# A gated two-layer Flamingo block on one core: rows sorted by expert ahead of the expert products, and the attention's V and probabilities as fp16 parts in three products

## The chip, the cores and the metric

The kernel runs on one core of a Trainium2 chip. The time is device microseconds (us) of one execution of the whole program, from x in device memory to the output in device memory. PE is the matrix engine (TensorE), DVE is VectorE, ACT is ScalarE, POOL is GpSimd, and SP is the engine that issues most transfers. SBUF is the on-chip memory of 128 partitions, and PSUM the accumulator memory into which PE writes.

## The reference, cut to what matters

```python
# x: (8, 224, 512)   ctx_1024: (8, 750, 512)   16 heads, head size 64 (layer 0) and 32 (layer 1)
x = x + tanh(g_xattn[0]) * L0_xattn(layernorm(x), ctx_1024, ctx_1024, mask0, ...)
x = x + tanh(g_ffn[0])   * L0_ffn(layernorm(x), ...)
x = x + tanh(g_xattn[1]) * L1_xattn(layernorm(x), ctx_1024, mask1, ...)
x = x + tanh(g_ffn[1])   * L1_ffn(layernorm(x), router_w, expert_weights)

# xattn: softmax(q k^T / sqrt(dh) + mask) v, then Wo and bo; 224 queries, 750 keys, per batch and head
# L0_ffn: its capacity is 8 // 16 = 0 tokens per head, so it is a layer norm with ln_g and ln_b
def L1_ffn(x, router_w, expert_weights):            # 8 experts of 512 x 512, the best 2 per row
    probs = softmax(x @ router_w.T)
    topk_vals, topk_idx = top_k(probs, 2)
    topk_w = topk_vals / (topk_vals.sum(-1, keepdims=True) + 1e-6)
    return sum over i in (0, 1) of (x @ expert_weights[topk_idx[i]] + topk_vals[i]) * topk_w[i]
```

## The kernel before

The program is a row of blocks in which each engine runs its own instruction list, with semaphores between them and a barrier at each block's end. Products of fp32 quality are made of fp16 parts: a value is split into a high and a low fp16 part (ACT writes the high part, DVE subtracts it to get the low one), and a product is high x high + high x low + low x high, three matmuls. Weights are scaled by WSCALE = 64.

**Attention.** Two layers, L0 (head size 64) and L1 (head size 32). Each runs one first block that prepares batch 0, a hardware loop of 7 blocks that does batch b's attention and then the projections (key, value and query jobs) of batch b + 1, and one last block. In a block the attention goes through 32 units (16 heads x 2 tiles of 112 queries) in software-pipelined steps. At step s, PE makes the scores of unit s (4 fp16 matmuls, L411 and L412), transposes the exponentials of unit s - 2 (6 fp32 transposes, L423, in two halves into the two banks of `ps_tr`), and does a share of the values product of a group of heads that was finished earlier (L437, function `values`): 3 fp32 matmuls per step. A group is 2 heads in L0 and 4 in L1, so that a head's output fills 64 or 32 of PE's 128 columns; `tile_position` puts the heads of a group beside each other. The values product starts 6 steps behind the scores in L0 and 10 in L1. DVE adds the mask and takes the row minimum of the scores (L764) and copies the second half of the transposes to `pt` (L776); ACT takes the exponential (L629) and copies the first half (L621). At the end of the block come normalising, the output product (L554 to L556), and the projection jobs, which go through a ring of 4 PSUM banks; a value job is 12 matmuls of 512 columns, and ACT copies its result to `v` as fp32 (L595).

**Expert layer.** The 8 x 224 = 1792 rows are 14 tiles of 128. The first block takes each tile through statistics, normalising, transposing (L1090), splitting (ACT L1135, DVE L1198) and the router's small matmuls (L1104), and puts one product of tile and expert 0 behind each. Then every tile is multiplied with all 8 experts, 2 per block, 14 x 8 = 112 products of 12 matmuls of 512 columns (`expert_product`, L1039 to L1041), and DVE adds each to `acc` with the row's weight for the expert, which is zero for six of the eight (L1244, L1249, L1323). The output is stored tile by tile behind the last expert.

## Time and profile before

| | |
|---|---|
| three runs | 2689.41, 2685.39, 2693.18 us, median 2689.41 |
| the profiled execution | 2685.01 us, its span in the trace 2683.3 us |
| mean granted PE clock | 0.97 of full |
| busy share of the span | PE 94%, DVE 57%, ACT 52%, POOL 12% |
| PE time by stage | attention and projections from 0 to 2349 us, expert layer from 2349 to 2683 us |

The busy share counts an engine as busy while an instruction runs on it, and PE's matmuls overlap in its pipeline. So the distance from one matmul's start to the next is what a matmul costs, and its own duration is longer.

### The profile page before, as it was taken

The page shows a single profiled execution, that of the slowest core. Times are in us where ns is not written, and L with a number is a line of the kernel's source. Part 1 is how long each engine was busy: PE and PEld are TensorE (multiplying, and loading weights), DVE is VectorE, ACT ScalarE, POOL GpSimd, SP SyncE. Part 2 cuts the span into 40 slices and gives each one's busy share as a digit, 9 for nine tenths or more (in the row PEclk, how much of TensorE's full clock was granted, in tenths as well). Part 3 has the DMA queues.
Part 4 walks back from the last instruction along what each step waited for, and adds up shares of the span by engine and source line. Part 5 has one row for each costly group of instructions (what it writes and reads, how often), then busy time and mean ns, then how long its engine had stood idle before and what let it go on. Part 6 is the DMA issues. An engine that isn't in the chain of part 4 may idle for free. (4 is left out here: it accounts for less than half of the span.)

```text
span 2683.3 us, 41831 instructions
## 1 busy us (share of the span) xinstructions
PE 2514.9 (94%) x16188; PEld 1678.6 (63%) x16188; DVE 1519.5 (57%) x3150; ACT 1383.8 (52%) x2874; POOL 335.1 (12%) x628
## 2 busy tenths in 40 slices
PE   6899999999999999999986999999999999989999
PEld 4576676766767667676664666666666666644444
DVE  6464555655546555465555756757567575655332
ACT  5554545545546454464544756757567575621000
POOL 2103003030030300302102010101101011020000
PEclk9899999999999999999997999999999999989999
DMA  6100010000100001001201110101101011020001
GB/s 168 45 24 31 15 47 21 24 30 15 47 21 24 31 15 47 17 6 47 77 1 51 48 54 0 53 7 47 53 0 53 4 50 44 9 88 32 32 0 55
DMA packets 46016, 96.01 MB, mean 36 GB/s; under 512 B 7728, under 2 KB 13872, under 8 KB 43848
## 3 DMA queue, kind: packets, MB, share of 16 engines
q1 hardware_dynamic: 40152, 92.60, 10.7%
q10 hardware_dynamic: 5744, 1.61, 0.3%
q8 instruction: 100, 1.64, 0.2%
q14 instruction: 20, 0.16, 0.0%
HBM read 70.90 MB, written 23.30 MB: 35 GB/s over the span
## 5 line engine op out<-in xcount | busy, mean ns | idle before, releaser
L764 DVE CUSTOM_DVE_ANT_0 L_slots<-ps_ring,L_negmask 112x750 f32<-112x750 f32 x512 | 480.1, 939 | 339.8 <-PE ps_ring L412 335.7
L629 ACT ACTIVATE L_slots<-L_slots,L_mins 112x750 f32<-112x750 f32 x512 | 471.1, 920 | 157.8 <-DVE L_mins L764 155.5
L423 PE MATMUL ps_tr<-ident,L_slots 112*125 112x112 f32 x3072 | 423.7, 274 | 2.1 <-ACT L_slots L629 2.0
L423 PEld LDWEIGHTS ps_tr<-ident,L_slots 112*125 112x125 f32 x3072 | 399.2, 189 | 35.9 <-issue 11.7
L411 PE MATMUL ps_ring<-L_k_parts,L_qhi 128*112 128x375 f16 x1024 | 354.6, 348 | 51.7 <-issue 31.0
L437 PE MATMUL ps_pv<-L_ptm,L_v 125*64 125x224 f32 (+1 forms) x3072 | 374.4, 365 | 0.1
L588 ACT ACTIVATE L_qhi<-L_q 64x224 f16<-64x224 f32 (+1 forms) x512 | 198.3, 387 | 311.7 <-DVE L_q L686 306.9
L412 PE MATMUL ps_ring<-L_k_parts,L_qlo 128*112 128x375 f16 x1024 | 336.9, 329 | 0.0
L621 ACT ACTIVATE L_ptm<-ps_tr 125x336 f32<-125x336 f32 x512 | 228.5, 446 | 192.8 <-PE ps_tr L423 191.0
L703 DVE SCALAR_TENSOR_TENSOR L_k_parts<-ps_ring,L_bk,L_k_parts 64x375 f16<-64x375 f32 x384 | 233.7, 609 | 153.1 <-ACT L_k_parts L609 147.7
L776 DVE COPY L_ptm<-ps_tr 125x336 f32<-125x336 f32 x512 | 257.4, 503 | 39.0 <-PE ps_tr L423 38.9
L609 ACT ACTIVATE L_k_parts<-ps_ring,L_bk 64x375 f16<-64x375 f32 x384 | 219.0, 570 | 102.7 <-PE ps_ring L510 92.2
L411 PEld LDWEIGHTS ps_ring<-L_k_parts,L_qhi 128*112 128x112 f16 x1024 | 134.3, 131 | 208.6 <-issue 126.2
L692 DVE TENSOR_TENSOR L_qlo<-L_q,L_qhi 64x224 f16<-64x224 f32 (+1 forms) x256 | 109.2, 426 | 211.9 <-ACT L_qhi L588 209.7
L437 PEld LDWEIGHTS ps_pv<-L_ptm,L_v 125*64 125x64 f32 (+1 forms) x3072 | 159.7, 122 | 79.6 <-issue 3.1
L947 POOL COPY L_qlo<-L_qlo 64x224 f16<-64x224 f16 (+1 forms) x256 | 104.0, 406 | 646.8 <-DVE L_xr L745 422.7
L1039 PE MATMUL ps_ring<-E_whi,E_xThi 128*128 128x512 f16 x448 | 173.0, 386 | 8.6 <-PEq L158 6.5
L884 POOL TENSOR_SCALAR L_rstd<-L_mv 112x1 f32<-112x1 f32 x64 | 14.8, 232 | 1270.0 <-DVE L_mv L719 1269.0
L1040 PE MATMUL ps_ring<-E_wlo,E_xThi 128*128 128x512 f16 x448 | 172.5, 385 | 0.0
L1041 PE MATMUL ps_ring<-E_whi,E_xTlo 128*128 128x512 f16 x448 | 172.4, 385 | 0.0
L508 PE MATMUL ps_ring<-L_ptm,arena 128*128 128x375 f16 x512 | 165.9, 324 | 6.5 <-issue 5.8
L509 PE MATMUL ps_ring<-L_ptm,arena 128*128 128x375 f16 x512 | 166.1, 324 | 0.0
(170 smaller groups left out, 3920.0 us busy)
## 6 DMA issues: line engine op xcount, KB each, us to landing
ctx_parts<-L_ptm SPq DMA_DIRECT2D x8, 1500.0 KB, 5.7
L_cT<-ctx_parts SPq DMA_DIRECT2D x8, 1500.0 KB, 9.3
L_k_parts<-in_ctx_dram SPq DMA_DIRECT2D x24, 448.0 KB
arena<-_ffn_expert_weights_dram SPq DMA_DIRECT2D x8, 1024.0 KB, 6.7
x_after<-L_xr SPq DMA_DIRECT2D x16, 448.0 KB, 3.1
L_mask_int<-in_mask_BxSxS_if_dram SPq DMA_DIRECT2D x8, 656.2 KB, 10.5
L_xq<-in_x_dram SPq DMA_DIRECT2D x8, 448.0 KB, 5.1
L_xr<-in_x_dram SPq DMA_DIRECT2D x8, 448.0 KB, 4.4
```

Source lines behind the costliest of these rows:

```text
L411: nc.tensor.matmul(o, q_hi, k, start=True, stop=False)
L412: last = nc.tensor.matmul(o, q_lo, k, start=False, stop=True)
L423: last = nc.tensor.transpose(ps_tr[0:MP, half, t * ST:(t + 1) * ST], slot(u)[:, m * MP:(m + 1) * MP], ident[0:ST, 0:ST])
L437: last = nc.tensor.matmul(ps_pv[b * DH:(b + 1) * DH, g % 2, 0:S], v[0:MP, m, h * DH:(h + 1) * DH], pt[:, g % 2, m, b, :], start=(m == 0), ...
L588: last = nc.scalar.activation(qhi[rows, j * G + g, :], q32[L.rows(g)[0], j % 2, :], ACT.Copy)
L609: last = nc.scalar.activation(k_parts[own, 2 * e + half, c * MC:(c + 1) * MC], o[own, 0:MC], ACT.Identity, bias=bk[own, e:e + 1])
L621: nc.scalar.activation(pt[:, g % 2, 0:3, head_of(u, G) % G, tile_of(u, G) * ST:(tile_of(u, G) + 1) * ST], ps_tr[0:MP, 0, 0:3 * ST].rearran ...
L629: nc.scalar.activation(slot(u), slot(u), ACT.Exp, bias=mins[:, u:u + 1], scale=-1.0, accum_out=sums[:, tile_of(u, G), head_of(u, G):head_o ...
L703: last = nc.vector.scalar_tensor_tensor(out=k[partner, :], in0=o[own, 0:MC], scalar=bk[own, e:e + 1], in1=k[own, :], op0=ALU.add, op1=ALU. ...
L764: nc.vector.tensor_tensor_reduce(out=slot(u).rearrange("p (c n) -> p c n", c=2), in0=ps_ring[0:ST, 2 * (u % 2):2 * (u % 2) + 2, 0:MC], in1 ...
L776: nc.vector.tensor_copy(pt[:, g % 2, 3:6, head_of(u, G) % G, tile_of(u, G) * ST:(tile_of(u, G) + 1) * ST], ps_tr[0:MP, 1, 0:3 * ST].rearra ...
L1039: nc.tensor.matmul(o, xT_hi[:, t, k, :], w_hi[:, e, k, :], start=(k == 0), stop=False)
```

## The change

**Attention.** `v` and `pt` keep their bytes but hold two fp16 parts each. ACT now copies both halves of the transposes as the high part (scaled by 64), and DVE makes both low parts with one operation each, reading the same PSUM bank and ACT's result. So DVE no longer copies a half, but waits for ACT twice per unit, and the two banks of `ps_tr` come free when DVE is done. The values product takes 9 fp16 matmuls per step in place of 3 fp32 ones, with the same tile positions and 224 columns each. A value job's result is split by ACT (high) and DVE (low), and its PSUM bank is freed by DVE in DVE's order.

**Expert layer.** One block in place of five. The rows go in two halves of 7 tiles (HT). For a half, DVE computes each row's two experts, PE counts ranks with small matmuls, and DVE turns them into each row's two places in a list sorted by expert, in which every expert starts at a multiple of 128. Any split of 1792 rows x 2 choices over 8 experts fits into 21 tiles of 128 per half (SLOT_TILES). POOL scatters each tile's normalised rows to DRAM with two indirect transfers (`scatter`), SP loads the 42 sorted tiles, and PE transposes each and multiplies it once, with the expert whose number it reads from `pick` into a register. ACT saves the product, SP stores it, and POOL gathers each row's two results with two indirect transfers per tile (`gather`); DVE adds them. All 8 experts' weights are split into parts ahead of the first product. The last block of L1 also clears the sorted lists in DRAM: 42 stores of 256 KB, on SP ahead of the load of `xr`.

```diff
 values(g, k):
-                        for i in range(3 * k, 3 * k + 3):
-                            m, b = i // G, i % G
+                        for i in range(9 * k, 9 * k + 9):
+                            (m, x), b = divmod(i // G, 3), i % G
+                            p_part, v_part = ((0, 0), (0, 1), (1, 0))[x]
                             h = g * G + b
                             last = nc.tensor.matmul(ps_pv[b * DH:(b + 1) * DH, g % 2, 0:S],
-                                                    v[0:MP, m, h * DH:(h + 1) * DH], pt[:, g % 2, m, b, :],
-                                                    start=(m == 0), stop=(m == MT - 1),
+                                                    v16[0:MP, v_part, m, h * DH:(h + 1) * DH],
+                                                    pt[:, p_part, g % 2, m, b, :],
+                                                    start=(m == 0 and x == 0), stop=(m == MT - 1 and x == 2),
                                                     tile_position=(0, b * DH), skip_group_check=True)
 ACT, unit u:
+                                for half, (ready, saved) in enumerate((("tr_a", "pt_hi_a"), ("tr_b", "pt_hi_b"))):
+                                    act.wait_ge(s[ready], u + 1)
+                                    nc.scalar.activation(
+                                        pt[:, 0, g % 2, 3 * half:3 * half + 3, head_of(u, G) % G, cols],
+                                        ps_tr[0:MP, half, 0:3 * ST].rearrange("p (t n) -> p t n", t=3), ACT.Copy,
+                                        scale=WSCALE).then_inc(s[saved], 1)
 DVE, unit u:
-                                dve.wait_ge(s["tr_b"], u + 1)
-                                nc.vector.tensor_copy(
-                                    pt[:, g % 2, 3:6, ...], ps_tr[0:MP, 1, 0:3 * ST]...).then_inc(s["pt_b"], 1)
+                                for half, (high, saved) in enumerate((("pt_hi_a", "pt_a"), ("pt_hi_b", "pt_b"))):
+                                    dve.wait_ge(s[high], u + 1)
+                                    nc.vector.scalar_tensor_tensor(
+                                        out=lo, in0=ps_tr[0:MP, half, 0:3 * ST].rearrange("p (t n) -> p t n", t=3),
+                                        scalar=WSCALE, in1=hi, op0=ALU.mult, op1=ALU.subtract).then_inc(s[saved], 1)
 DVE, value job:
+                            dve.wait_ge(s["v_hi_done"], sum(k == "value" for k, _ in jobs[:r + 1]))
+                            nc.vector.scalar_tensor_tensor(out=v16[0:MP, 1, m, cols], in0=o[0:MP, :],
+                                                           scalar=1.0 / WSCALE, in1=v16[0:MP, 0, m, cols],
+                                                           op0=ALU.mult, op1=ALU.subtract).then_inc(s["free_dve"], 1)
 expert layer, POOL:
+                def scatter(t):
+                    h, j = divmod(t, HT)
+                    pool.wait_ge(s["spots_ready"], h + 1)
+                    for i in range(2):
+                        nc.gpsimd.indirect_dma_start(sorted_x[h][:, :],
+                                                     bass.IndirectOffsetOnAxis(ap=spot_at[:, h, j, i:i + 1], axis=0),
+                                                     xn[:, t, :], None).then_inc(s[f"scattered{h}"], 16)
+                def gather(t):
+                    h, j = divmod(t, HT)
+                    if j == 0:
+                        for r, count in enumerate(y_stores((h + 1) * SLOTS)):
+                            pool.wait_ge(s[f"y_stored{r}"], count)
+                    if t >= GR:
+                        pool.wait_ge(s["both_added"], t - GR + 1)
+                    ... (two indirect transfers into g[:, t % GR, i, :])
+                ... (POOL's order: deviation(0..6), scatter(0..6), deviation(7..13), scatter(7..13), gather(0..13))
 expert layer, PE:
+                pe.wait_ge(s["w_lo_done"], NE)
+                for n in range(NSLOT + 1):
+                    if n < NSLOT:
+                        transposes(TT + n)
+                    if n == RANKS_AT:
+                        ranks(1)
+                    if n >= 1:
+                        ...
+                        e = pe.value_load(pick[0:1, h, i:i + 1], min_val=0, max_val=NE - 1)
+                        expert_product(n - 1, e)
 L1's last block, SP, ahead of the load of xr:
+                            sp.wait_ge(s["zeros_made"], 1)
+                            for j in range(2 * SLOT_TILES):
+                                h, i = divmod(j, SLOT_TILES)
+                                sp.dma_start(shared["sorted_x"][h][i * P:(i + 1) * P, :], zero_rows(arena))\
+                                  .then_inc(s["rows_zeroed"], 16)
```

Where the instructions stand shows in three places. On PE, in L0's loop block, one of the steady steps before:

```order
L411 MATMUL ps_ring<-L_k_parts,L_qhi 112x375
L412 MATMUL ps_ring<-L_k_parts,L_qlo 112x375
L411 MATMUL ps_ring<-L_k_parts,L_qhi 112x375
L412 MATMUL ps_ring<-L_k_parts,L_qlo 112x375
L423 MATMUL ps_tr<-ident,L_slots 125x112 x6
L437 MATMUL ps_pv<-L_ptm,L_v 64x224 x3
```

and the same place of the changed kernel, whose lines are numbered anew:

```order
L422 MATMUL ps_ring<-L_k_parts,L_qhi 112x375
L423 MATMUL ps_ring<-L_k_parts,L_qlo 112x375
L422 MATMUL ps_ring<-L_k_parts,L_qhi 112x375
L423 MATMUL ps_ring<-L_k_parts,L_qlo 112x375
L434 MATMUL ps_tr<-ident,L_slots 125x112 x6
L449 MATMUL ps_pv<-L_ptm,L_v 64x224 x9
```

Only the last row differs: nine matmuls where three stood. On DVE, two steps at the same place before (L764 is the masked minimum with its second half, L776 the copy of a half of the transposes, L791 the copy of a finished group):

```order
L764 ISA L_slots,L_mins<-ps_ring,L_negmask 112x750 [waits tr_b,scores_ready]
L764 ISA L_mins 112x1
L776 COPY L_ptm<-ps_tr 125x3x112 [waits tr_b]
L764 ISA L_slots,L_mins<-ps_ring,L_negmask 112x750 [waits tr_b,scores_ready]
L764 ISA L_mins 112x1
L776 COPY L_ptm<-ps_tr 125x3x112 [waits pv_ready,tr_b]
L791 COPY L_ao<-ps_pv 128x224 [waits pv_ready]
```

and in the changed kernel:

```order
L785 ISA L_slots,L_mins<-ps_ring,L_negmask 112x750 [waits tr_b,scores_ready]
L785 ISA L_mins 112x1
L799 SCALAR_TENSOR_TENSOR L_ptm<-ps_tr,L_ptm 125x3x112 [waits pt_hi_a]
L799 SCALAR_TENSOR_TENSOR L_ptm<-ps_tr,L_ptm 125x3x112 [waits pt_hi_b]
L785 ISA L_slots,L_mins<-ps_ring,L_negmask 112x750 [waits tr_b,scores_ready]
L785 ISA L_mins 112x1
L799 SCALAR_TENSOR_TENSOR L_ptm<-ps_tr,L_ptm 125x3x112 [waits pt_hi_a]
L799 SCALAR_TENSOR_TENSOR L_ptm<-ps_tr,L_ptm 125x3x112 [waits pt_hi_b]
L813 COPY L_ao<-ps_pv 128x224 [waits pv_ready]
```

A unit has two DVE operations behind the minimum instead of one, and both wait for ACT. On PE in the expert layer, a sorted tile of the changed kernel begins so (`arena` holds the loaded rows here; the three matmul rows come four times):

```order
L1197 MATMUL ps_tr<-ident,arena 128x128
L1197 MATMUL ps_tr<-ident,arena 128x128 x3
L1271 TENSOR_LOAD E_pick
L1271 ISA x2
L1241 ISA
L1241 MATMUL ps_ring<-E_whi,E_xT 128x512
L1242 REGISTER_ALU
L1242 MATMUL ps_ring<-E_wlo,E_xT 128x512
L1243 MATMUL ps_ring<-E_whi,E_xT 128x512
```

Before, a product was the twelve matmuls alone. The register load, its checks and the address arithmetic now stand between a tile's transposes and the product of the tile before it.

## Rows read from the trace of the kernel before

**Rows 1.** The page's line of PE: busy time, share of the span, instructions.

```profile
PE 2514.9 (94%) x16188; PEld 1678.6 (63%) x16188; DVE 1519.5 (57%) x3150; ACT 1383.8 (52%) x2874; POOL 335.1 (12%) x628
```

**Rows 2.** Stretch, us; PE, PEld, DVE, ACT, POOL busy; PEclk; DMA share; GB/s.

```profile
1613.00:1653.00 40.00, 40.00 (x335) 28.36 (x332) 29.50 (x68) 30.47 (x64) 3.18 (x7) 1.00 0.00 0
2349.00:2361.00 12.00, 3.76 (x30) 2.63 (x31) 7.43 (x14) 3.19 (x4) 5.53 (x11) 0.50 0.86 306
```

**Rows 3.** Timeline of PE, L0: start us, us, engine, line, operation, count.

```profile
331.26 0.97 PE L437 MATMUL ps_pv<-L_ptm,L_v 125*64 125x224 f32 x6
...
333.58 0.97 PE L437 MATMUL ps_pv<-L_ptm,L_v 125*64 125x224 f32 x6
334.48 0.37 PE L411 MATMUL ps_ring<-L_k_parts,L_qhi 128*112 128x375 f16 x1
```

**Rows 4.** Timeline of PE, L1, from one values product to the next.

```profile
1507.40 0.58 PE L437 MATMUL ps_pv<-L_ptm,L_v 125*32 125x224 f32 x6
1507.91 0.37 PE L411 MATMUL ps_ring<-L_k_parts,L_qhi 128*112 128x375 f16 x1
...
1509.33 0.39 PE L437 MATMUL ps_pv<-L_ptm,L_v 125*32 125x224 f32 x3
```

**Rows 5.** Timeline of PE, only what runs between 1507.38 and 1507.50.

```profile
1507.40 0.39 PE L437 MATMUL ps_pv<-L_ptm,L_v 125*32 125x224 f32 x3
```

**Rows 6.** Timeline of PE in a query job, fp16 matmuls of 224 columns.

```profile
390.86 0.26 PE L524 MATMUL ps_ring<-L_xThi,arena 128*128 128x224 f16 x1
...
391.05 0.26 PE L523 MATMUL ps_ring<-L_xTlo,arena 128*128 128x224 f16 x1
```

**Rows 7.** Timeline of DVE in L1's first steps, no values product yet.

```profile
1603.55 0.94 DVE L764 CUSTOM_DVE_ANT_0 L_slots<-ps_ring,L_negmask 112x750 f32<-112x750 f32 x1
...
1604.42 0.50 DVE L776 COPY L_ptm<-ps_tr 125x336 f32<-125x336 f32 x1
1604.90 0.94 DVE L764 CUSTOM_DVE_ANT_0 L_slots<-ps_ring,L_negmask 112x750 f32<-112x750 f32 x1
```

**Rows 8.** Groups of instructions: busy us, mean ns of one | idle before.

```profile
L849 DVE SCALAR_TENSOR_TENSOR arena<-ps_tr,arena 128x512 f16<-128x512 f32 x8 | 5.4, 690 | 10.2 <-ACT arena L668 10.0
L629 ACT ACTIVATE L_slots<-L_slots,L_mins 112x750 f32<-112x750 f32 x512 | 471.1, 920 | 157.8 <-DVE L_mins L764 155.5
L621 ACT ACTIVATE L_ptm<-ps_tr 125x336 f32<-125x336 f32 x512 | 228.5, 446 | 192.8 <-PE ps_tr L423 191.0
```

**Rows 9.** Timeline of ACT, the last operation of an L1 block.

```profile
1707.24 0.60 ACT L595 ACTIVATE L_v<-ps_ring 125x512 f32<-125x512 f32 x1 [1.44 <-PE ps_ring L518]
```

**Rows 10.** Timeline of SP: the loads that open the expert layer.

```profile
2349.45 1.91 SPq L1058 DMA_DIRECT2D E_acc<-x_after  x4
```

**Rows 11.** Timeline of PE in the expert layer, one tile to the next.

```profile
2368.62 0.60 PE L1090 MATMUL ps_tr<-ident,E_xn 128*128 128x128 f32 x4
2369.05 0.17 PE L1104 MATMUL ps_pv<-E_rhi,E_xThi 128*128 128x8 f16 x1
...
2369.46 0.38 PE L1039 MATMUL ps_ring<-E_whi,E_xThi 128*128 128x512 f16 x1
...
2372.04 0.49 PE L1090 MATMUL ps_tr<-ident,E_xn 128*128 128x128 f32 x3
```

**Rows 12.** The low part of one expert's weights on DVE: busy us, mean ns.

```profile
L1168 DVE SCALAR_TENSOR_TENSOR E_wlo<-arena,E_whi 128x2048 f16<-128x2048 f32 x3 | 6.8, 2278 | 3.3 <-ACT E_whi L1125 3.3
```

**Rows 13.** Timeline of DVE in the routing, 14 tiles between the two rows.

```profile
2412.92 0.17 DVE L1218 MAX8 E_top<-E_probs 128x8 f32<-128x8 f32 x1
...
2419.59 0.22 DVE L1220 CAST E_at_f<-E_top_at 128x112 f32<-128x112 uint32 x1
```

**Rows 14.** Transfers of 256 KB: KB each, median us from issue to landing.

```profile
out_dram<-E_acc SPq DMA_DIRECT2D x14, 256.0 KB, 2.0
E_acc<-x_after SPq DMA_DIRECT2D x1, 256.0 KB, 3.3
```

**Rows 15.** Timeline of DVE in L1's last block, where `xr` is first needed.

```profile
2341.36 0.69 DVE L742 TENSOR_TENSOR L_scratch<-ps_pv,L_bo 112x512 f32<-112x512 f32 x1 [3.55 <-PE ps_pv L556]
```

More of the change, by code:

```diff
@@ L397, in _ @@
                     if not kv:
-                        sp.wait_ge(s["next_loaded"], 64 if first else 48)
+                        sp.wait_ge(s["next_loaded"], 64)
+                        if not first:
+                            sp.wait_ge(s["rows_zeroed"], 16 * 2 * SLOT_TILES)
                 @block.tensor
@@ L905, in _ @@
                         pool.wait_ge(s["zeroed"], 2)
+                    if not kv and not first:
+                        nc.gpsimd.memset(zero_rows(shared["arena"]), 0.0).then_inc(s["zeros_made"], 1)
                     if kv:
@@ L966, in freed @@
 def freed(jobs, r):
-    is_value = jobs[r][0] == "value"
-    count = sum((kind == "value") == is_value for kind, _ in jobs[:r + 1])
-    return ("free_act" if is_value else "free_dve"), count
+    return "free_dve", r + 1
 def flat(x):
@@ L1009, in expert_layer @@
     gate = gates[:, 3:4]
+    HT = TT // 2
+    SLOTS = SLOT_TILES
+    NSLOT = 2 * SLOTS
+    YR, XR, GR, TR = 4, 4, 4, 3
+    EXP_AT, RANKS_AT = 0, 3
     with ExitStack() as ctx:
@@ L1031, in expert_layer @@
         bias = sb("bias", [P, TT])
         gate_w = sb("gate_w", [P, 1])
-        even_out = sb("even_out", [P, TT, D])
-        def expert_product(o, e, t):
-            for k in range(KT):
-                nc.tensor.matmul(o, xT_hi[:, t, k, :], w_hi[:, e, k, :], start=(k == 0), stop=False)
-                nc.tensor.matmul(o, xT_hi[:, t, k, :], w_lo[:, e, k, :], start=False, stop=False)
-                last = nc.tensor.matmul(o, xT_lo[:, t, k, :], w_hi[:, e, k, :], start=False, stop=(k == KT - 1))
-            return last
@@ new lines, in expert_layer @@
+        expert_no, slot_no, tile_edge = sb("expert_no", [P, NE]), sb("slot_no", [P, SLOTS]), sb("tile_edge", [P, HT])
+        before, ones = sb("before", [P, P], F16), sb("ones", [P, P], F16)
+        lower = sb("lower", [P, NE, NE])
+        fills, pairs = sb("fills", [P, NE, HT]), sb("pairs", [P, NE, NE])
+        tiles_of, base, end = sb("tiles_of", [P, NE]), sb("base", [P, NE]), sb("end", [P, NE])
+        place = sb("place", [P, HT, NE])
+        spots = sb("spots", [P, HT, 2, NE])
+        spot = sb("spot", [P, HT, 2])
@@ new lines, in _ @@
+                for _ in route(0):
+                    pass
+                for t in range(HT, TT):
+                    row_stats(t)
+                for e in range(3, NE):
+                    split_low(e)
+                weights(0)
+                for t in range(HT, TT + 1):
+                    if t < TT:
+                        row_norm(t)
+                    if t > HT:
+                        row_low(t - 1)
+                second = route(1)
+                next(second)
+                for m in range(NSLOT):
+                    row_low(TT + m)
+                    if m == EXP_AT + 1 or m == RANKS_AT + 1:
+                        next(second, None)
+                    if m == RANKS_AT + 2:
+                        weights(1)
```

641 lines of the change are left out of this document (357 added, 284 removed).

## Prediction

> **What bounds the kernel now.** I read the page first, then the busy time by stretch, then timelines of single steps. PE is busy for 94% of the span [rows 1]. In steady attention it has no gap at all, 40.0 of 40 us at the full clock, while DVE and ACT fill about three quarters [rows 2]. So a removed PE microsecond counts there, until another engine's list is as long. One step takes 2.32 us in L0 (331.26 to 333.58) and 1.93 us in L1 (1507.40 to 1509.33), and the values product, from its start to the next scores, holds 0.90 and 0.51 us of it [rows 3, 4]. The expert layer begins at 2349.45 and lasts to the end of the span at 2683.3: 334 us [rows 10]. It is 112 products of 2.58 us (2369.46 to 2372.04) [rows 11], 289 us, with little beside them.
>
> **Attention, the values product.** The question is what nine fp16 matmuls cost where three fp32 ones stood. The three of L1 start together: a window of 0.12 us catches three of the step's six records (each fp32 matmul shows as two) [rows 5]. So matmuls at different tile positions run side by side. The two sets of three fill 0.51 us with what follows; in L0 only two run side by side, and it is 0.90 us. An fp16 matmul of 224 columns costs 0.095 us even with new weights each time (390.86 to 391.05 for two) [rows 6]. Side by side, nine make 5 rounds in L0 (2 heads) and 3 in L1 (4 heads). Counting 0.095 us a round, 0.10 us for the turn to the next full-width matmul and 0.03 us for the first weights, that is 0.60 us in L0 and 0.42 us in L1 (together 0.13 us: what L1's 0.51 us leaves over two sets of 0.19 us, an fp32 record taking as long as two fp16 matmuls; L0's 0.90 us leaves 0.14 over four). The PE step becomes 2.32 - 0.30 = 2.02 us in L0 and 1.93 - 0.09 = 1.84 us in L1.
>
> **Attention, DVE and ACT.** A DVE step without values is 1.35 us (1603.55 to 1604.90) [rows 7]; it is the minimum, at 0.87 us to the next start, and the copy, at 0.48. The low part needs two operations of 336 columns that read PSUM and fp16. The nearest row is the same operation with 512 columns at 690 ns [rows 8]. A column costs DVE about 1.04 ns (the weights' 2048 columns take 2278 ns against 690 for 512) [rows 8, 12], so 336 columns take 0.50 us, as the copy does. Back to back that adds 0.42 to 0.48 us, and DVE's step becomes 1.77 to 1.83 us. ACT's is at most 0.92 + 2 x 0.45 = 1.82 us [rows 8]. L0 stays with PE at 2.02 us. In L1 the three engines nearly tie, and I take 1.84 us. But in the first steps of a batch, where PE has no values product (4 steps with transposes in L0, 8 in L1), the step rises from about 1.35 to 1.77 us: DVE becomes the bound there, a loss of 0.42 us a step. I also checked the wait chain: a half's transposes, ACT's high part, DVE's low part and the release of the bank take about 1.6 us, below each step.
>
> **Attention, the projections.** A block ends with ACT's copy of the last value job, 0.60 us [rows 9]; now DVE's 0.69 us [rows 8] follows it, so each block end comes 0.7 us later. In between, the ring's banks are now freed in DVE's order. In L1, DVE is nearly full there (it waits in line for ACT's query parts), and walking the job list by hand with 0.6 us more for each of 6 value jobs, PE waits about 1.3 us more per batch. In L0 it is PE that leads, and I take 0.3.
>
> Per batch in L0: 25 steady steps x -0.30 = -7.5; about 5 values-only steps at the end x -0.30 = -1.5; 4 first steps x 0.42 = +1.7; +0.7; +0.3: -6.3, so -50 us for 8. In L1: 20 x -0.09 = -1.8; -0.09 x 10 = -0.9; 8 x 0.42 = +3.4; +0.7; +1.3: +2.7, so +21 us for 8. **Attention: -29 us.** L1 alone loses.
>
> **Clearing the lists.** 42 stores of 256 KB and 3.5 MB of loads go ahead of `xr` on SP. At the 306 GB/s of a busy stretch [rows 2] 14.2 MB take 46 us. The block's loads start some 70 us before DVE first needs `xr` at 2341 [rows 15]. I cost it at nothing; if `xr` came late, the residual and the store of x behind it would be late by the difference, at most a few us.
>
> **Expert layer, up to the first sorted product.** Half 0's seven tiles are no longer under products, so the order is DVE's: about 1.9 us per tile (statistics, normalising, low part), two weight splits of 2.3 us [rows 12], and waits for a PE at half clock (0.50 in the first 12 us [rows 2]): logits at +24 us after the layer's start. Routing: the 14 tiles' maxima took 6.7 us (2412.92 to 2419.59) [rows 13], seven take 3.3; some 20 small operations at 0.2 to 0.3 us, one weight split and the ranks on PE bring the places at +36 us. Then 14 indirect transfers on POOL, whose price c no row shows. Below: 256 KB at 306 GB/s, 0.85 us. Above: a whole load of 256 KB from issue to landing, 3.3 us [rows 14]. I take 1.3 us, since POOL can issue the next while one travels: +54 us. After them POOL owes the deviations of tiles 7 to 13, about 1.3 us each (11 operations filled 5.5 us, three per tile [rows 2]), DVE meanwhile the last five weight splits (11 us), so half 1's logits, which stand ahead of the first sorted tile in PE's list, come at +67, and the first product at +70 us.
>
> **Expert layer, the products.** 42 in place of 112, each with four transposes: 2.58 + 0.43 (2368.62 to 2369.05) [rows 11] = 3.01 us, 126 us in all; plus 4 us for half clock at the start and for half 1's routing in DVE's list between the low parts. The last product ends at +200 us. Half 1's scatters (18 us) lie beside half 0's products (63 us). The register load stands in PE's list one product ahead of its use, and the low part that a product waits for is there 1.6 us after its transposes; so PE's sequencer should have an idle microsecond for it. Cost 0.
>
> **Expert layer, the tail.** DVE adds only after its last low part, so with a ring of 4, gathers 4 to 6 start about 2 us before the last product ends, and half 1's seven follow: 20 transfers x 1.3 = 26 us, then landing, two additions and a store of 2.0 us [rows 14]: +30 us. The layer takes 230 to 232 us instead of 334: **-102 us**.
>
> The sum is 2683.3 - 29 - 102 = 2552 us of span. The profiled execution's time was 1.7 us over its span, and the median of the runs is 4.4 us over that time, so against the median 2689.4 - 131 = 2558 us.
>
> One rule speaks against the values term. The Trainium skill (TensorE: Matmul & The Clock Gate, Part 3: Packing small matmuls, The mechanism) says that a weight load overlaps running matmuls only when the row group differs; here all tiles share their rows. The trace does not bear it out for full-width weights, which change every 0.095 us. How it would end is the second rival below.
>
> **Rivals.**
> First, indirect transfers at 3.3 us each. The 34 that count (14 ahead of the products, 20 behind) cost 2.0 us more each: +68 us, 2626 us. For it: POOL is the slowest engine, and it builds 128 rows' addresses in software. Against: nothing in the list makes it wait for a landing. The Trainium skill (DMA: Bandwidth & Descriptors, Anatomy of one DMA, SWDGE path) gives 2.0 us plus bytes over 436 GB/s for a POOL transfer, 2.6 us here by its figures; no run here shows it yet, and as latency it changes nothing but the landing.
> Second, weights exposed. If each round of narrow tiles shows 0.04 us of its loads (L1's first round shows 0.03 of them by the same reckoning), a step costs 0.20 us more in L0 and 0.12 in L1: 0.32 x 30 x 8 = +77 us, 2635 us. For it: with 64 or 32 columns there are more loads per matmul column. Against: [rows 5, 6].
> Third, the register load stops PE. If PE drains before each, a stop costs between ACT's shortest operation, 0.45 us [rows 8], and a transfer's way, 2.0 us [rows 14]: 42 stops are +19 to +84 us; at 1 us each, 2600 us. For it: the address is needed before the matmul can be issued at all. Against: the load has no fresh data to wait for. The Trainium skill (DMA: Bandwidth & Descriptors, Latency and other measured facts) gives about 0.6 us as the floor of such a load; no row of this kernel has one on PE.
> Fourth, on the other side: no concurrency for fp16. Nine in a row are 0.86 + 0.13 = 0.99 us or more, so L0's step is 2.41 and L1's 2.41 us. Against my sum +0.39 x 30 x 8 + 0.57 x 30 x 8 = +230 us: 2788 us, slower than before. It decides from 0.27 us per step over my values times in both layers (131 us over 480 steps). Against it stand the three starts in 0.12 us [rows 5]; the operand is fp32 there, and that is all that differs.
>
> **How the numbers follow.** The forecast as it stands: 56%. Dear transfers 14%, exposed weights 9%, stopping loads 13%, no concurrency 3%, and 5% for less than I sum (c of 0.85 us takes 15 us off, and DVE at 1.77 lets L0's step come below 2.02). I take 2520 to 2640 us: the low end is c at its bound with 20 us of attention, the high end covers the first three rivals alone, not two together. Faster by over 0.3% (8 us, about what a measurement of this kernel can tell from no change) has 95%, within it 1%, slower 4%.
>
> **What the changed profile would show.** Nine L449 records per step, in L0 two at a time 0.095 us apart; the distance between L0's score starts 2.02 us and L1's 1.84; DVE's minimum every 1.77 us in a batch's first steps; POOL's transfers 1.3 us apart; the first sorted product near 70 us after the layer's loads, one tile every 3.0 us and no gap of PE beside the register load; 30 us from the last matmul to the end. Wrong would be a distance between POOL's transfers over 2 us, gaps of PE ahead of L1241, or L449 records that start one after another.

## The result and the profile after

The changed kernel takes 2641.55 us (median of 2639.7, 2646.1, 2641.22, 2641.89) where the kernel before takes 2687.4 us beside it: ratio 0.9829, 95% interval 0.9807 to 0.9851. It is faster by 46 us, where 131 were forecast, and 1.6 us above the range. That it is so near the range's end says nothing for the working: the range reached that far for rivals that did not come true. Its profiled span is 2638.0 us, 45.3 us below that of before.

The page of the changed kernel: PE's busy share fell from 94% [rows 1] to 88%, and the code queue q8 carried 162 packets (100 before).

```profile
PE 2315.4 (88%) x17070; PEld 1642.1 (62%) x17070; DVE 1795.5 (68%) x3801; ACT 1564.4 (59%) x3457; POOL 394.6 (15%) x692
...
q8 instruction: 162, 2.65, 0.4%
```

Two rows of SP mark the stages after (start us, us, engine, line): the store of x behind L0's last block, and the loads that open the expert layer.

```profile
1378.94 0.35 SPq L401 DMA_DIRECT2D x_after<-L_xr  x1
...
2397.63 2.37 SPq L1102 DMA_DIRECT2D E_acc<-x_after  x2
```

And the same store in the kernel before, whose expert layer opens at 2349.45 [rows 10].

```profile
1415.55 0.35 SPq L392 DMA_DIRECT2D x_after<-L_xr  x1
```

| stage | before | after | difference | forecast |
|---|---|---|---|---|
| L0 and what is ahead of it | 1415.6 | 1378.9 | -36.6 | -50 |
| L1 | 933.9 | 1018.7 | **+84.8** | +21 |
| expert layer | 333.9 | 240.4 | -93.5 | -102 |

So the miss of 86 us is in L1 for three quarters. L1's steady step did what was forecast: the timeline of PE after shows 1.81 us from one values product to the next (1.93 in [rows 4]; forecast 1.84), with nine fp16 matmuls in 0.39 us up to the next scores. L0's is 2.01 us in the rows below and 2.02 in the next step (forecast 2.02; 2.32 in [rows 3]).

```profile
499.79 0.67 PE L449 MATMUL ps_pv<-L_ptm,L_v 125*64 125x224 f16 x9
500.38 0.37 PE L422 MATMUL ps_ring<-L_k_parts,L_qhi 128*112 128x375 f16 x1
...
501.80 0.67 PE L449 MATMUL ps_pv<-L_ptm,L_v 125*64 125x224 f16 x9
...
1600.81 0.46 PE L449 MATMUL ps_pv<-L_ptm,L_v 125*32 125x224 f16 x9
1601.20 0.37 PE L422 MATMUL ps_ring<-L_k_parts,L_qhi 128*112 128x375 f16 x1
...
1602.62 0.46 PE L449 MATMUL ps_pv<-L_ptm,L_v 125*32 125x224 f16 x9
```

L1's looped block, however, grew from 112.4 us (from one block's first score to the next's, mean of seven) to 123.8. The timeline of PE at such a block's start shows two stops, which wait for nothing that the profile can name ("issue"):

```profile
1572.05 0.56 PE L422 MATMUL ps_ring<-L_k_parts,L_qhi 128*112 128x375 f16 x1 [6.20 <-issue]
1578.28 0.55 PE L434 MATMUL ps_tr<-ident,L_slots 112*125 112x112 f32 x1 [2.19 <-issue]
```

Before there was one of 1.77 us, PE's own sequencer at the barrier:

```profile
1596.36 0.37 PE L411 MATMUL ps_ring<-L_k_parts,L_qhi 128*112 128x375 f16 x1 [1.77 <-PEq L158]
```

SP had passed the barrier by then: it issued the block's first load at 1568.36, 3.7 us ahead of PE. The stretches (columns as in [rows 2]) behind the two starts show PE's clock at its lower level, 0.50, after, and full before. After the change the level is 0.50 until 1583.8 (the second row):

```profile
1572.00:1580.00 8.00, 5.76 (x20) 3.85 (x21) 3.07 (x7) 2.55 (x6) 0.00 (x0) 0.50 0.93 300
1570.20:1583.80 13.60, 9.56 (x34) 7.15 (x35) 5.96 (x13) 5.62 (x12) 0.00 (x0) 0.50 0.69 216
```

```profile
1596.00:1604.00 8.00, 7.05 (x48) 5.62 (x49) 6.38 (x14) 5.64 (x13) 0.00 (x0) 1.00 0.79 266
```

The view of transfers names the suspect. In a stretch of five looped L1 blocks (1596 to 2160 us) the kernel before has no instruction packet at all, only this queue:

```profile
q1 hardware_dynamic: 5520, 17.92, 10.2%
```

The changed kernel has 45 packets on queue q8 from 1572 to 2196 us, nine a block and 16 KB each:

```profile
q8 instruction: 45, 0.74, 0.5%
```

### The profile page after: what moved, and what is told of

It is laid out like the page before. It is cut to its first block and busy times, and to the rows that moved or that the text cites. A ratio compares the mean times of both kernels' runs of the same rounds, so it can differ in the third digit from the quotient of the medians.

```text
span 2638.0 us, 45410 instructions
## 1 busy us (share of the span) xinstructions
PE 2315.4 (88%) x17070; PEld 1642.1 (62%) x17070; DVE 1795.5 (68%) x3801; ACT 1564.4 (59%) x3457; POOL 394.6 (15%) x692
## 5 line engine op out<-in xcount | busy, mean ns | idle before, releaser
L799 DVE SCALAR_TENSOR_TENSOR L_ptm<-ps_tr,L_ptm 125x336 f16<-125x336 f32 x1024 | 471.9, 501 | 50.6 <-ACT L_ptm L636 47.0
L636 ACT ACTIVATE L_ptm<-ps_tr 125x336 f16<-125x336 f32 x1024 | 408.2, 448 | 127.0 <-PE ps_tr L434 104.9
L434 PE MATMUL ps_tr<-ident,L_slots 112*125 112x112 f32 x3072 | 439.5, 280 | 47.0 <-DVE L_ptm L799 30.5
L422 PE MATMUL ps_ring<-L_k_parts,L_qhi 128*112 128x375 f16 x1024 | 366.6, 359 | 82.8 <-issue 71.6
L423 PE MATMUL ps_ring<-L_k_parts,L_qlo 128*112 128x375 f16 x1024 | 348.6, 341 | 0.0
L449 PE MATMUL ps_pv<-L_ptm,L_v 125*64 125x224 f16 (+1 forms) x4608 | 272.1, 263 | 2.4 <-DVE L_ptm L799 1.4
L713 DVE TENSOR_TENSOR L_qlo<-L_q,L_qhi 64x224 f16<-64x224 f32 (+1 forms) x256 | 112.6, 440 | 211.9 <-ACT L_qhi L601 209.7
L449 PEld LDWEIGHTS ps_pv<-L_ptm,L_v 125*64 125x64 f16 (+1 forms) x4608 | 161.7, 102 | 52.3 <-issue 5.1
L521 PE MATMUL ps_ring<-L_ptm,arena 128*128 128x375 f16 x512 | 166.2, 325 | 6.4 <-issue 5.7
L522 PE MATMUL ps_ring<-L_ptm,arena 128*128 128x375 f16 x512 | 166.5, 325 | 0.0
L523 PE MATMUL ps_ring<-L_ptm,arena 128*128 128x375 f16 x512 | 166.1, 324 | 0.0
L529 PE MATMUL ps_ring<-arena,L_ptm 128*125 128x512 f16 x384 | 147.0, 383 | 9.6 <-DVE L_k_parts L724 4.5
L423 PEld LDWEIGHTS ps_ring<-L_k_parts,L_qlo 128*112 128x112 f16 x1024 | 142.0, 139 | 20.2
```

The costliest lines, as they stand in the source:

```text
L422: nc.tensor.matmul(o, q_hi, k, start=True, stop=False)
L423: last = nc.tensor.matmul(o, q_lo, k, start=False, stop=True)
L434: last = nc.tensor.transpose(ps_tr[0:MP, half, t * ST:(t + 1) * ST], slot(u)[:, m * MP:(m + 1) * MP], ident[0:ST, 0:ST])
L449: last = nc.tensor.matmul(ps_pv[b * DH:(b + 1) * DH, g % 2, 0:S], v16[0:MP, v_part, m, h * DH:(h + 1) * DH], pt[:, p_part, g % 2, m, b, :] ...
L522: nc.tensor.matmul(o[:, 0:MC], w_hi, c_lo, start=False, stop=False)
L636: nc.scalar.activation(pt[:, 0, g % 2, 3 * half:3 * half + 3, head_of(u, G) % G, cols], ps_tr[0:MP, half, 0:3 * ST].rearrange("p (t n) -> ...
```

## The experiments

**Theory (code).** PE's instructions come from device memory in packets of 16 KB. A loop is called resident here when its blocks bring no such packets. L1's loop stayed in PE's instruction memory before, and does not now, so that at each jump back PE waits for its own first packets. **Rivals:** the longer chain of ACT and DVE at a block's end; contention with the block's loads; and, later, added instructions as such. All times of kernels below are medians, with the ratio to the kernel before on the same chip. That kernel's own median was 2687 us beside the changed kernel, 2696 beside e1 to e4, 2694 beside e5 to e8, 2700 beside e9 to e12 and 2697 beside e13 and e14, so times from different chips are comparable to some 10 us only, and the ratios and the traces decide; "block" is the mean of L1's seven looped blocks in the trace.

| kernel | us | ratio (95%) | block | gap at its start |
|---|---|---|---|---|
| changed | 2641.6 | 0.983 (0.981 to 0.985) | 123.8 | 5.8 to 6.2 + 2.0 to 3.1 |
| e1, loops written out | 2551.5 | 0.947 (0.944 to 0.950) | 116.5 | 2.1 |
| e2, L1 in fp32 | 2618.6 | 0.971 (0.967 to 0.975) | 121.0 | 5.0 to 6.5 + 2.5 to 3.5 |
| e3, sorted experts alone | 2598.2 | 0.965 (0.962 to 0.968) | 112.4 | 1.75 |
| e4, products joined | 2663.6 | 0.989 (0.986 to 0.992) | 126.2 | 5.7 to 6.2 + 2.1 to 3.4 |
| e5, e2 moved by 100 | 2559.7 | 0.950 (0.946 to 0.953) | 112.7 | 1.75 |
| e6, before moved by 128 | 2721.8 | 1.011 (1.006 to 1.016) | 117.2 | 1.75 or 5.6 to 6.8 |
| e7, before moved by 256 | 2695.8 | 0.999 (0.997 to 1.001) | 112.8 | 1.75 |
| e8, written out, L1 in fp32 | **2529.4** | **0.939** (0.935 to 0.943) | 112.8 | 1.3 |
| e9, before written out | 2653.4 | 0.983 (0.981 to 0.985) | 113.7 | 1.3 |
| e10, loads held back | 2615.0 | 0.969 (0.967 to 0.971) | 119.9 | 5.7 to 6.0, no second |
| e11, L0 in fp32 | 2661.2 | 0.986 (0.985 to 0.988) | 119.9 | 5.7 to 6.2, no second |
| e12, e4 moved by 100 | 2602.8 | 0.964 (0.962 to 0.966) | 118.5 | 2.5 |
| e13, changed, moved by 28 | 2598.4 | 0.964 (0.961 to 0.967) | 116.5 | 2.5 |
| e14, changed, moved by 20 | 2649.0 | 0.982 (0.981 to 0.984) | 124.7 | 5.7 to 6.2 + 5.5 to 6.3 |

**e1: the loops written out.**

```diff
-            with nc.Fori(0, B - 1) as b:
+            for b in range(B - 1):
                 batch_block(s, b, b + 1)
```

> The changed kernel with the batch loops of both attention layers written out (seven looped blocks become seven copies of the same instructions), nothing else. Two theories for the 9 to 10 us that each L1 block is longer than forecast. Code theory: PE's looped body grew from 770 to 866 matmul and weight-load pairs and no longer stays in the engine's instruction memory, so PE waits for its own code at each jump back (6.0 us gap at a block's start, 1.75 before), and the half clock after the gap costs the rest. Without jumps the gap falls to the 2.35 us that the last, unlooped block shows, 6 to 9 us less per L1 block (42 to 63 us), and L0's gap of 5.8 to 6.2 us falls by 3 to 5 us per block (21 to 35 us): 2541 to 2580 us. Chain theory: the longer block end (ACT's high part, then DVE's low part of the last value job) and DVE's longer first steps make the gap; then nothing changes, 2630 to 2645 us.

90 us less, by one line (for L1, expected 42 to 63 us: the stage is 967.5 us, 51 less). The gap fell to 2.08 us and the L1 block to 116.5 us. The chain of ACT and DVE is the same in this kernel, so it isn't the cause of these 51 us. What it does cost is 0.75 us a gap: 2.08 us here, 1.33 us in the kernel before written out (e9).

```profile
1534.58 0.34 PE L422 MATMUL ps_ring<-L_k_parts,L_qhi 128*112 128x375 f16 x1 [2.08 <-PEq L161]
```

**e2, e3: each layer's part.** e2 brings L1's fp32 product and copies back (three matmuls a step), e3 those of L0 too. Cut to PE's loop; `split` is true for L0 alone in e2, and false in e3:

```diff
-                        for i in range(9 * k, 9 * k + 9):
+                        for i in range(3 * k, 3 * k + 3) if not split else ():
+                            m, b = i // G, i % G
+                            ... (the matmul of the kernel before)
+                        for i in range(9 * k, 9 * k + 9) if split else ():
```

> The changed kernel with L1's values product as before (V and probabilities fp32, three matmuls a step, ACT and DVE one copy each); L0 keeps the fp16 parts and the expert layer keeps the sorted rows. Every theory that puts the loss of 84.8 us into L1's values change expects L1's stage back at 934 us, its block at 112.6 us, the gap at a block's start at 1.75 us: 2641.5 - 85 = 2557 us. If part of the L1 loss came from the 42 clearing stores or from L0, the time stays above that: 2565 us or more.

> The kernel before with the sorted expert layer alone: both attention layers with fp32 values. If the two changes add up, this is 2687 - 94 = 2594 us (the expert layer took 240.4 us in place of 334) and the attention stages are those of before, 1415.6 and 934 us, but for the clearing stores, which my forecast costs at nothing. If the clearing stores delay the last L1 block, its 75 us grow to more than 77 and the time lies above 2597 us.

e3 came out as expected: the sorted layer alone gives its 3.5% (94 us). Its median of 2598.2 us is 1 us beyond the line drawn for late clearing stores, but on a chip whose kernel before was 8.6 us slower too. In the trace the 42 stores cost L1's last block nothing: the expert layer opens at 2349.47 us, before at 2349.45. e2 was the surprise: 2618.6 us, not 2557. L1's instructions are those of before, one for one, yet its blocks have both gaps (at 1568.88):

```profile
1568.88 0.56 PE L424 MATMUL ps_ring<-L_k_parts,L_qhi 128*112 128x375 f16 x1 [6.47 <-issue]
1575.77 1.60 PE L436 MATMUL ps_tr<-ident,L_slots 112*125 112x112 f32 x6 [3.27 <-issue]
```

So the split in L1 does not make this loss. What differs for L1's loop is only that L0's code ahead of it is longer, by 96 pairs of weight load and matmul in L0's loop and 96 in its last block: 384 instructions, one and a half packets, if a packet holds 256. That size is an estimate: in the changed kernel's steady steps packets come 12.3 us apart, and the three distances from 1599.30 to 1636.21 us hold 757 instructions of PE, 252 each.

**e4: fewer instructions in L1.**

```diff
-                        for i in range(9 * k, 9 * k + 9):
+                        for i in range(6 * k, 6 * k + 6) if joined else ():
+                            (m, x), b = divmod(i // G, 2), i % G
+                            h = g * G + b
+                            parts = slice(0, 2 - x)
+                            ... (the matmul, with pt[:, parts, g % 2, m, b, :]: 448 columns for x = 0, 224 for x = 1)
```

> The changed kernel, but in L1 the products of V's high part with both parts of the probabilities are one matmul of 448 columns into two halves of a bank, which DVE adds when it saves a group (one more operation of 224 columns per group, four a block). The columns that PE streams are the same, but its instructions fall from 866 pairs to 770, the number of the kernel before; ACT's and DVE's parts are unchanged. Code theory: the body stays resident again, the gap at a block's start is about 2.4 us, the block 115 to 117 us, no instruction packets in the looped L1 blocks: 2641 - 60 to 75 = 2566 to 2581 us. Chain theory: gap 6 us as before the edit, and DVE has four more operations: 2640 to 2655 us.

It went against me: 770 pairs as before, and still 2663.6 us. So the number of instructions alone does not decide. Both e2 and e4 told me to look at where the loop lies.

**e5, e6, e7: the loop moved.** PE idles 16.5 us in L1's first block, and there I put matmuls of one column, each four PE instructions (the trace of e13 has 28 more than that of the changed kernel, for seven). The comment in the cut gives the count of each run:

```diff
+                    if not attn and not first:
+                        for _ in range(25):      # e5 and e12: 25, e6: 32, e7: 64, e13: 7, e14: 5
+                            nc.tensor.matmul(ps_ring[0:1, 3, 0:1], ident[:, 0:1], ident[:, 0:1],
+                                             start=True, stop=True)
```

> The kernel with L1's values in fp32 (the one that came out at 2618.6 us, with the gap at each L1 block's start though L1's own instructions are those of before) with 25 matmuls of one column, 100 PE instructions, ahead of L1's loop, in a place where PE is idle for 16 us. Page theory: code comes in packets of 16 KB, which hold about 128 matmul and weight-load pairs; L1's loop, some 1590 PE instructions, stays resident only if it lies in few enough packets, which hangs on where it starts. L0's growth (96 pairs in the loop and 96 in the last block, 384 instructions, one and a half packets) moved it by half a packet. 100 more move it back into place: gap 1.75 us, block 112.6 us, no instruction packets in L1's looped blocks, 2618 - 60 = 2555 to 2562 us. Rival, the state that L0 leaves behind (more code in all, or fetches that came later): nothing changes, 2615 to 2622 us.

> The kernel before, with 32 matmuls of one column (128 PE instructions, half a packet) ahead of L1's loop, and nothing else. Page theory: L1's loop now starts as in the kernel with L1's values in fp32, one packet more is touched, and each of the seven looped blocks gets a gap of 5 to 6 us at its start and the half clock behind it: block 120 to 121 us, 7 x 8.5 = +60 us: 2745 to 2755 us where the kernel before has 2689 to 2696. Rival (it is the split or the sorted layer, not the place of the code): no change beyond 2 us.

> The control of the last: the kernel before with 64 such matmuls (256 PE instructions, a whole packet) at the same place. Page theory: the loop starts at the same place within a packet as before, so nothing changes: within 3 us of the kernel before, L1 block 112.6 us. If added instructions as such did it, this would be slower than the kernel with half as many.

e5 fell by 59 us to 2559.7, with the gap of before, and no instruction packet in its looped L1 blocks:

```profile
1567.06 0.37 PE L424 MATMUL ps_ring<-L_k_parts,L_qhi 128*112 128x375 f16 x1 [1.78 <-PEq L161]
```

e6, half a packet further on than the untouched kernel, lost 27 us (expected 60, so the theory as it stood missed by half), and e7, a whole packet, lost nothing. In e6's profile three of the six jumps back load the code anew (at 1596.10, 1944.6 and 2178.8; the first row below), three do not (the second row), and bring no packets. Its seven blocks are 30.5 us longer than e7's, 10 us for each of the three.

```profile
1596.10 0.56 PE L411 MATMUL ps_ring<-L_k_parts,L_qhi 128*112 128x375 f16 x1 [5.57 <-issue]
...
1713.92 0.37 PE L411 MATMUL ps_ring<-L_k_parts,L_qhi 128*112 128x375 f16 x1 [1.76 <-PEq L158]
```

**e8, e9: written out, with L1 in fp32, and the kernel before.** The edits are those of e1 and e2.

> A version meant to beat both: both loops written out, L0 with fp16 parts, L1's values in fp32 as before, sorted expert layer. L0's block is 160.5 to 161 us as in the first unrolled kernel. L1's block was 112.6 us with the values in fp32 and resident code and 116.06 us written out with fp16 parts; my forecast of the split's cost in L1 was +2.7 us a block. If written-out code is as good as resident code, L1's block is 112.6 to 113 us here: 2551.5 - 8 x 3 = 2524 to 2530 us. If written-out code costs something itself in L1, the block stays near 115 us and the time near 2545 us.

> The kernel before with both loops written out. Code theory: L0's loop never was resident (gap of 5.0 us at each looped block's start, instruction packets all through), so its blocks of 170.2 us lose 3.3 us of gap and 1 to 2 us of half clock: 165 to 166 us; L1's were resident, so they stay at 112.6 us. 7 x 4.5 = -32 us: 2655 to 2663 us. It also gives the split's own worth in L0 without code loading in it: 161.2 us with fp16 parts written out; my forecast of -6.3 us a block would ask for 167.5 us here. Chain theory: no change, 2689 to 2696 us.

e8 came out as expected, e9 2 us below its range, and its L1 block is 113.7 us where I had 112.6. The clock goes with it: the three L1 blocks that have 3.4 us at the lower level take 112.4 to 112.6 us, the two with 6.8 us 113.9, and the two with 10.2 us 115.4. Why the clock falls more often in some is not shown. e9 also shows that L0's loop, which is longer (1042 pairs), was never resident, not before either: written out, its block goes from 170.9 to 166.4 us. Against e1's 161.35 us that makes the split worth -5.0 us a block in L0. e8 is the fastest version, ratio 0.939 where the changed kernel has 0.983.

**e10: the block's loads held back.**

```diff
+                    if attn and kv:
+                        sp.wait_ge(s["scores_ready"], 6)
```

> The changed kernel with each looped block's transfers (in L1 3.5 MB: two x loads, the context parts, the mask) held back until six score steps have run. Contention theory: the instruction packets at the block's start are slow because they travel beside these loads; then L1's first gap (6.0 us) and the second at the transposes (2.2 to 3.1 us) shrink by 1 to 3 us together: 2641 - 7 to 20 us = 2621 to 2634 us. Plain latency theory: a packet takes as long on idle queues, gaps unchanged, 2638 to 2645 us; x_after0's residual and the context parts are needed 60 us later, so the delay costs nothing.

Ratio 0.969 for 0.983, a span 24 us shorter, and with 2615.0 us better than my range (2621 to 2634). The first gap stayed (5.7 to 6.0 us), with no load beside it; the second went. In the changed kernel the second packet starts 6.7 us behind the first (1575.80 after 1569.07), among the loads, in e10 3.1 us (1576.49 after 1573.38). So the loads make the second stop, not the first, and the time at the clock's lower level behind the start fell too, from 13.7 to 6.8 us.

**e11, e12: the other half, and e4 moved.**

> The changed kernel with L0's values as before (fp32) and L1's as fp16 parts. L1's loop starts where it did in the kernel before, but its 1780 PE instructions are one short of seven packets of 256, so from almost any start they touch eight. Page theory: the gap of 5 to 6 us stands in all or most of the seven blocks, L1 block 123 to 126 us, L0 170 us: 2641 + 37 = 2670 to 2680 us, close to the kernel before (2689) though the expert layer has its 94 us. If only the start's place counted, L1's block would be 116 us and the time 2641 + 37 - 63 = 2615 us.

> The kernel with L1's two products of V's high part joined (2663.6 us, 770 pairs in the loop as before, yet not resident) with 25 matmuls of one column, 100 PE instructions, ahead of L1's loop. Page theory: the loop is back in seven packets, gap 2.1 to 2.5 us, and its block is that of the split's own price: 116.1 us as written out, plus at most 4 x 0.45 us for the four additional DVE operations: 116 to 118 us, 2663 - 7 x 11 = 2580 to 2592 us. Rival (the joined form is slower in itself): block above 122 us, 2625 us or more.

e11: 2661.2 us, 9 us under the expected range, and a block of 119.9 us where I had 123 to 126, because I had counted the second stop. (Its 1780 instructions are 12 fewer than seven packets of 256, not one.) The first gap is in all looped blocks although the loop starts where it did before; the second is not there; by the count below the loop's first packet holds 152 of its instructions and not 24. So L1's loop of 866 pairs isn't resident from that place either. e12: the loop is resident (gap 2.5 us, no packets), the block 118.5 us, 0.5 above my range, and the time 11 us above it; the joined form costs 2 us a block more than the plain one, so it is no gain.

**e13, e14: the changed kernel itself, moved by 28 and by 20 instructions.** In the changed kernel PE runs 12 pairs behind the jump before it stops for the second packet. So the loop starts 24 instructions ahead of a packet's end.

> The changed kernel with 7 matmuls of one column (28 PE instructions) ahead of L1's loop, in a place where PE is idle for 16 us, and nothing else. In the changed kernel PE runs 12 pairs, 24 instructions, after the jump and then stops for 2.2 us, until the second packet is there: so its loop begins 24 instructions ahead of a packet's end. 28 more let it begin 4 instructions into the next packet, and its 1780 instructions then lie in seven packets (252 + 6 x 256 = 1788). Page theory, seven packets stay resident: L1 block 116 us as written out, gap 2.1 to 2.4 us, no instruction packets in the looped blocks: 2641.5 - 7 x 9.3 = 2572 to 2582 us. If what counts is the number of instructions, or if the loop must leave a packet's room, nothing changes: 2636 to 2646 us.

> The same with 5 such matmuls, 20 PE instructions. Page theory: the loop begins 4 instructions ahead of a packet's end, touches eight packets, and is loaded anew in each block: the gap of 6 us stays, with the second stop right behind it or in one with it, block 123 to 127 us, 2636 to 2650 us. Two matmuls of one column more or less then decide over 65 us. If added instructions help by themselves, this is as fast as the kernel with 7.

With seven tiny matmuls more the changed kernel is resident (transfers from 1570 to 2150 us, first row), with five it is not (second fence, same stretch):

```profile
q1 hardware_dynamic: 5520, 17.92, 9.8%
```

```profile
q1 hardware_dynamic: 4966, 16.85, 9.3%
q8 instruction: 42, 0.69, 0.5%
```

The timelines of PE at a block's start, e13 and then e14. From e14's first row to its second stop PE runs two pairs, the four instructions that it should have left in the packet:

```profile
1569.77 0.37 PE L422 MATMUL ps_ring<-L_k_parts,L_qhi 128*112 128x375 f16 x1 [2.51 <-PEq L161]
```

```profile
1570.43 0.56 PE L422 MATMUL ps_ring<-L_k_parts,L_qhi 128*112 128x375 f16 x1 [6.24 <-issue]
1577.05 0.56 PE L422 MATMUL ps_ring<-L_k_parts,L_qhi 128*112 128x375 f16 x1 [5.75 <-issue]
```

The spans are 2588.2 and 2643.4 us. The time of e13 lies 16 us above my range. The seven looped blocks have only six jumps back between them, and I had multiplied by seven, with 9.3 us from the longest blocks; the seven blocks together are 51.6 us shorter than in the changed kernel, 8.6 a jump. Its chip also ran the kernel before 9.5 us slower than the one from which I started, and its runs spread (2589 to 2615 us), as e6's did.

Put together, with a packet's end 24 instructions behind the changed kernel's loop start, and the lists' lengths (770 or 866 pairs and, by the trace, 48 semaphore, drain and branch instructions): before, e3, e5, e7, e12 and e13 touch seven packets and are resident at every jump; changed, e2, e4, e11 and e14 touch eight and are loaded at every one; e6 touches eight and is loaded at some. The Trainium skill (Runtime: NRT & Kernel Launch, Instruction fetch mechanics) gives PE 128 KiB of instruction memory, filled in blocks of 16 KiB, which is eight. The packets of 16 KB are in these traces; of the eight, by these runs, only seven are safe for a loop. Why e6 keeps its eight in some blocks, and e2 with the same start within a packet never, stays open, and so does why nine packets come in a block that touches eight.

## Why the prediction missed

**Right.** The cost of nine fp16 matmuls (2.02 us a step in L0; 1.81 in L1), with narrow tiles side by side, so rivals two and four fall. Their own parts are right too, not only the sum: 0.59 and 0.39 us for the nine, 0.60 and 0.42 forecast. DVE as the bound of a batch's first steps: its timeline shows the minimum every 1.72 us after the change, where I had 1.77 and before it was 1.35 [rows 7].

```profile
1592.37 0.93 DVE L785 CUSTOM_DVE_ANT_0 L_slots<-ps_ring,L_negmask 112x750 f32<-112x750 f32 x1
...
1594.09 0.93 DVE L785 CUSTOM_DVE_ANT_0 L_slots<-ps_ring,L_negmask 112x750 f32<-112x750 f32 x1
```

The clearing at nothing (e3). The sorted tile of 3.03 us (SP's stores, 3.02 in the rows below; 3.01 forecast) and no gap of PE ahead of the later products, so the register load is hidden and rival three falls. Transfers by POOL at 1.27 us each where DVE splits no weights, 1.3 forecast, so rival one falls too; the 2.2 us of some of them, a sign that I had named for being wrong, has another cause (below).

```profile
2540.14 0.32 SPq L1097 DMA_DIRECT2D sorted_y<-arena  x1
...
2543.16 0.32 SPq L1097 DMA_DIRECT2D sorted_y<-arena  x1
```

**The failed step: "in L1: 20 x -0.09 ... +2.7, so +21 us for 8".** That sum has every engine's time and no term for fetching PE's own code. Of L1's 84.8 us, 51 are code: the stage is 967.6 us in e13 (1380.67 to 2348.22), resident, against 1018.7. Per jump that is 8.6 us: 3.5 of the first gap (5.8 to 6.2 for 2.5), 2.5 of the second (2.0 to 3.1), and 2.6 that are left. The last goes with the clock, which is at its lower level for 109 us of the seven looped blocks in the changed kernel and for 31 in e13; e9's blocks price 3.4 us of the lower level at 1.5 us, but no run takes the clock away from the stops, so its share here is argued and not shown. No rival of the prediction has this term either. The sign was in the profile of before: packets on q8 up to 1579 us, none in L1's blocks after that, and a gap of 5.0 to 5.5 us at L0's jumps beside 1.75 us at L1's. The view of waits had both kinds of gap, over both layers (us in total, times, longest); I had read it, and not asked what "issue" was.

```profile
PE ps_ring L411 <- issue: 31.0, 6, 5.4
PE ps_ring L411 <- PEq L158: 16.7, 10, 1.8
```

**Mis-sized: the split in L1,** +34 us for +21 (e13 against before; e1's 967.5 us agree). The block is 116.5 for 112.4 us: 4.1, where I had 2.7. The ten first intervals cost 3.8 us (3.4 forecast: 16.85 for 13.03). What I left out is the statistics of the next x on DVE in steps 10 and 20. With DVE as the bound they are no longer under PE: 2.56 us to the next minimum (1594.09 to 1596.65) where it was 2.12 before, so in these two steps the split costs 0.4 us each where I had counted a gain.

```profile
1596.65 0.94 DVE L785 CUSTOM_DVE_ANT_0 L_slots<-ps_ring,L_negmask 112x750 f32<-112x750 f32 x1
```

**Mis-sized: L0,** -36.6 us for -50. Without code in it (e1 against e9) the split gives -5.0 us a block for -6.3, in part the same statistics steps again (2.79 and 2.54 us in place of 2.02). In the looped blocks it is -4.9, which makes 10 of the 13 us. The rest lies in the layer's first and last block: the first score comes at 117.47 us for 114.55, 2.9 later where my sum has 1.0, and the last block gains 5.6 for 7.3. Code adds little here. The gap at L0's jumps went from 5.0 to 5.5 us to 5.75 to 6.2, 0.8 us in the mean, and by 0.75 us where the loops are written out too (1.33 to 2.08), so that is DVE's later end, the +0.7 of the forecast.

**Mis-sized: the expert layer,** -93.5 for -102 us. The last matmul starts 206.7 us after the layer's loads (2604.32, 200 forecast), and the end is 33.7 us behind it (30 forecast). Up to the first product it was 79.5 us (2477.10) for 70, and from there to the last matmul 127 for 130. Logits were there at +29 (24), the places at +40 (36), and the 14 scatters took 23 us in place of 18. Their rows say why: beside five of DVE's weight splits, POOL needs 1.90 us for a transfer, else 0.96.

```profile
2443.05 0.96 POOL L1137 DMA_INDIRECT sorted_x<-E_xn,E_spot_at  x1 [0.30 <-issue]
...
2443.71 11.06 DVE L1347 SCALAR_TENSOR_TENSOR E_wlo<-arena,E_whi 128x2048 f16<-128x2048 f32 x5
...
2453.71 1.90 POOL L1137 DMA_INDIRECT sorted_x<-E_xn,E_spot_at  x1 [0.31 <-issue]
...
2455.91 0.96 POOL L1137 DMA_INDIRECT sorted_x<-E_xn,E_spot_at  x1 [0.30 <-issue]
```

The Trainium skill (SBUF — State Buffer, SBUF: two separate sides) says that DVE and GpSimd share a pair of SBUF ports under an exclusive lock, held for a whole instruction. By it a DVE operation with two SBUF inputs, as the split is, takes the pair against a GpSimd operation that reads SBUF. These rows agree with one transfer let through per split: five splits in 11.06 us are 2.21 us each, and POOL's transfers beside them come 2.20 us apart (2453.71 to 2455.91). No run here takes the splits away from the scatters, so the cause is not shown.

## What to carry to other kernels

An edit that adds instructions to a hardware loop, or only ahead of one, can make the engine load the loop's code anew at each jump back: before forecasting, look at the instruction queue in the profile of before (does it go quiet inside the loop?) and at the gap at the loop's start ("issue" of 5 to 6 us or the sequencer's 1.8). If the body is near seven packets, count its instructions and where it starts, and cost the reload at each jump; writing the loop out (e1, e8) or moving its start (e13) gets the time back. When one engine becomes the bound, every other operation on it, however rare, leaves its cover: list them before summing steps.

## What was not expected of the hardware

- A loop's place in memory is worth 2%: 28 PE instructions of no use in place of 20 took 51 us off the median (e13 against e14), and 128 of them put 27 us on the kernel before (e6).
- Written-out code costs PE little: packets arrive ahead of need (gap 1.3 us at a barrier in e8, where the resident loop has 1.75), and L1's block is 112.8 us in e8 and 113.7 in e9, against 112.4.
- From the first code packet's start to PE's first matmul it is 2.4 us with no load beside it (e10, 1573.38 to 1575.79) and 3.0 us among the loads (1569.07 to 1572.05); there PE's clock is 0.50 from 1570.2 to 1583.8.
